# Low part of the expert weights on VectorE, the third norm's turn in bank 0, and batch 1's second layer in two halves

## The edit

Three things are done.

1. ACT no longer scales EWF in place: its rounding to float16 scales as it writes. The subtraction that leaves the low part goes from POOL's `tensor_tensor` to a `scalar_tensor_tensor` on DVE, (EWF x 64) less EW1, between `normed(0, 0)` and `gated(1)`; ACT's row 96 waits for DVE instead of POOL, and scales too.
2. `turn3(0)` writes bank 0 instead of bank 7, and waits for `gated(1)` (v_xr 2), the last reader of bank 0, which `turn2(1)` waited for ahead of it before.
3. `layer2b(1)` is cut into its two token tiles: the first is called behind `turn3(0)`, the second behind `heads(0)`, both ahead of `logits(0)`; before, both stood behind `logits(0)`. It no longer waits for XT3.

```diff
@@ tables @@
-        T3 = 7
+        T3 = 0
@@ up (tensor_program) @@
-                    pe.wait_ge(a_ew, 3)
+                    pe.wait_ge(a_ew, 2)
@@ layer2b @@
-                if b == 0:
-                    pe.wait_ge(a_silu, 4)
-                else:
-                    pe.wait_ge(a_xt3, 1)
@@ turn3 @@
                     bk = bank(T3)
-                    pe.wait_ge(a_xt2, 4)
+                    pe.wait_ge(v_xr, 2)
@@ tensor_program @@
             layer1b(0, range(4))
-            pe.wait_ge(a_ew, 2)
-            pe.wait_ge(v_xr, 2)
             turn2(1)
             layer2b(0, range(2))
             layer1b(1, range(4))
             turn3(0)
+            layer2b(1, (0,))
             heads(0)
+            layer2b(1, (1,))
             logits(0)
-            layer2b(1, range(2))
             for k in range(NP):
                 up(k)
@@ vector_program @@
             normed(0, 0, half(Y0, 0), half(XN, 0))
+            ve.wait_ge(a_ew, 1)
+            ve.scalar_tensor_tensor(out=EW1[64:98, :], in0=EWF[64:98, :], scalar=SC, in1=EW1[64:98, :],
+                                    op0=ALU.mult, op1=ALU.subtract).then_inc(v_ewl, 1)
             gated(1)
@@ scalar_program @@
             ac.wait_ge(l_ew, 16)
-            ac.activation(EWF[0:98, :], EWF[0:98, :], ACT.Copy, scale=SC).then_inc(a_ew, 1)
-            ac.wait_ge(a_ew, 1)
-            ac.activation(EW1[0:98, :], EWF[0:98, :], ACT.Copy).then_inc(a_ew, 1)
+            ac.activation(EW1[0:98, :], EWF[0:98, :], ACT.Copy, scale=SC).then_inc(a_ew, 1)
...
             turned2(1)
-            ac.wait_ge(g_ew, 1)
-            ac.activation(EW1[96:97, :], EWF[96:97, :], ACT.Copy).then_inc(a_ew, 1)
+            ac.wait_ge(v_ewl, 1)
+            ac.activation(EW1[96:97, :], EWF[96:97, :], ACT.Copy, scale=SC).then_inc(a_ew, 1)
@@ pool_program @@
             norm_root(0, 1)
-            po.wait_ge(a_ew, 2)
-            po.wait_ge(g_nrs, 2)
-            po.tensor_tensor(EW1[64:98, :], EWF[64:98, :], EW1[64:98, :], ALU.subtract).then_inc(g_ew, 1)
-            po.wait_ge(g_ew, 1)
             for b in range(B):
```

More of the change, by code:

```diff
@@ L228, in flamingo_kernel @@
          v_dr, v_pi, v_di, v_yi, v_yr, v_xr, v_y0, v_nst, v_nag, v_nep, v_xn, v_b2a, v_w2l, v_xt2l, v_s2l, v_s, v_x2, v_xt3, v_hf, v_hl, v_ts, v_max,
-         v_rd, v_rt, v_ex, v_wq, v_mul, v_ac, v_fin) = (sem("v_" + n) for n in (
+         v_rd, v_rt, v_ex, v_wq, v_mul, v_ac, v_ewl, v_fin) = (sem("v_" + n) for n in (
              "on", "hpz", "xrr", "one", "sc", "xst", "xag", "xep", "xa", "x1", "zst", "zag", "zep", "zg", "zn", "zp", "wnd", "taps", "xtl", "w1l", "s1l", "pr",
              "dr", "pi", "di", "yi", "yr", "xr", "y0", "nst", "nag", "nep", "xn", "b2a", "w2l", "xt2l", "s2l", "s", "x2", "xt3", "hf", "hl", "ts", "max",
-             "rd", "rt", "ex", "wq", "mul", "ac", "fin"))
-        g_zr, g_half, g_xrs, g_zrs, g_nrs, g_b2b, g_xb, g_x1, g_pi, g_di, g_dr, g_hh, g_hl, g_bo, g_xo, g_ew, g_ac = (
-            sem("g_" + n) for n in ("zr", "half", "xrs", "zrs", "nrs", "b2b", "xb", "x1", "pi", "di", "dr", "hh", "hl", "bo", "xo", "ew", "ac"))
+             "rd", "rt", "ex", "wq", "mul", "ac", "ewl", "fin"))
+        g_zr, g_half, g_xrs, g_zrs, g_nrs, g_b2b, g_xb, g_x1, g_pi, g_di, g_dr, g_hh, g_hl, g_bo, g_xo, g_ac = (
+            sem("g_" + n) for n in ("zr", "half", "xrs", "zrs", "nrs", "b2b", "xb", "x1", "pi", "di", "dr", "hh", "hl", "bo", "xo", "ac"))
         def third(b):
```

## The program it belongs to

```
x1 = layernorm(x)
y  = ffn1(x1) * conv(layernorm(z @ W_in))       # conv: rfft, product, irfft, every second row
y  = ffn2(y)                                    # layernorm, @W2a, silu, @W2b, + residual
x  = x + tanh(g_xattn) * y
h  = layernorm(x) @ Wm + bm                     # 8 heads of 32
w  = softmax(h_head @ expert_emb)               # 16 experts, the best 2 are kept
hm = gelu(h_head @ W1[e] + b1[e])               # 32 -> 128, for each expert e
x  = x + tanh(g_ffn) * (sum_e w_e (hm @ W2[e] + b2[e])) @ Wo + bo
```

## The kernel as it stood

| | us |
|---|---|
| median of 2 runs (165.19 to 165.31) | 165.25 |
| the profiled execution | 165.33 |
| its span on the slowest core, core 6 | 163.4 |
| spans of the 8 cores | 160.9 to 163.4 |

### Its profile

The page is one execution under the profiler, slowest core; times in us unless marked ns, Lnnn a source line. Parts: engine busy times, 40 slices in busy tenths (PEclk is TensorE's granted clock), DMA queues, the critical chain, the costliest instruction groups (busy, mean ns, idle before and its releaser), DMA issues.

```text
span 163.4 us, 2409 instructions; the slowest of 8 cores (160.9 to 163.4 us)
## 1 busy us (share of the span) xinstructions
PE 143.2 (88%) x860; PEld 70.6 (43%) x860; DVE 100.1 (61%) x205; ACT 96.7 (59%) x119; POOL 58.6 (36%) x49
## 2 busy tenths in 40 slices
PE   6999689999999469779589998964979999999993
PEld 1358537448888258567014532211122232322351
DVE  4017791999354872459991379999995333433372
ACT  3721475539102433549999788544265997799930
POOL 2006001901410920400130132864668365466650
PEclk9999959999999969999955999998799999999999
DMA  4799998100000000000000399922304999380001
GB/s 66 199 308 272 230 271 354 65 4 0 0 0 0 0 0 4 2 0 0 0 0 0 90 237 231 231 88 77 115 0 132 231 228 221 79 233 8 0 4 64
DMA packets 6546, 16.52 MB, mean 101 GB/s; under 512 B 1505, under 2 KB 2913, under 8 KB 6306
## 3 DMA queue, kind: packets, MB, share of 16 engines
q1 hardware_dynamic: 6534, 16.37, 38.1%
HBM read 15.58 MB, written 0.79 MB: 100 GB/s over the span
## 4 chain that ended last, share of the span: by engine, by line
PE 54%; DVE 23%; ACT 8%; DMA 5%; issue 4%; POOL 3%; SPq 1%; DVEq 0%; POOLq 0%
PE PS L334 13%; PE PS L350 11%; DMA X<-in_x 5%; PE PS L572 4%; PE PS L584 4%; DVE XN L656 3%; DVE XA L833 3%; PE PS L403 3%; ACT SPEC L1032 3%; PE PS L427 2%; PE PS L597 2%; PE PS L526 2%; POOL SM L1154 2%; PE PS L369 2%; PE PS L549 2%
## 5 line engine op out<-in xcount | busy, mean ns | idle before, releaser
L1032 ACT ACTIVATE SPEC<-PS 128x1024 f32<-128x1024 f32 x40 | 38.6, 1029 | 6.7 <-PE PS L334 6.0
L334 PE MATMUL PS<-TS,EW 98*128 98x512 f16 x124 | 35.0, 405 | 2.4 <-ACT SPEC L1032 2.4
L1208 POOL TENSOR_TENSOR W<-W,XA 128x512 f32<-128x512 f32 x18 | 23.2, 1291 | 16.9 <-DVE XA L833 15.9
L334 PEld LDWEIGHTS PS<-TS,EW 98*128 98x128 f16 x124 | 9.6, 99 | 34.5 <-ACT SPEC L1032 17.2
L350 PE MATMUL PS<-SPEC,E 128*32 128x512 f32 x152 | 21.3, 650 | 2.9 <-DVE XA L833 2.7
L1154 POOL TENSOR_TENSOR SM<-SM 128x2 f32<-128x2 f32 (+1 forms) x6 | 5.4, 903 | 40.1 <-DVE SM L671 27.9
L1208 POOL TENSOR_TENSOR W<-W,XT 128x512 f32<-128x512 f32 x10 | 12.8, 1277 | 9.1 <-DVE XT L833 8.6
L833 DVE SCALAR_TENSOR_TENSOR XA<-PS,CV,HW 128x512 f32<-128x512 f32 x10 | 7.4, 744 | 5.8 <-PE PS L350 5.8
L833 DVE SCALAR_TENSOR_TENSOR XA<-PS,CV,S 128x512 f32<-128x512 f32 x9 | 6.6, 746 | 6.1 <-PE PS L350 6.1
L1046 ACT ACTIVATE XT<-PS,CV 128x256 f32<-128x256 f32 x4 | 2.0, 561 | 12.2 <-PE PS L369 12.2
L1032 ACT ACTIVATE EWF<-PS 128x1024 f32<-128x1024 f32 x6 | 6.1, 1055 | 4.8 <-PE PS L334 4.8
(11 more groups left out here) (177 smaller groups left out, 265.6 us busy)
## 6 DMA issues: line engine op xcount, KB each, us to landing
S<-wtd SPq DMA_DIRECT2D x32, 128.0 KB, 3.1
HW<-wtd SPq DMA_DIRECT2D x32, 128.0 KB, 3.5
W<-in_w SPq DMA_DIRECT2D x2, 512.0 KB, 12.9
W<-in_w SPq DMA_DIRECT2D x1, 1024.0 KB, 18.9
EWF<-in_ew SPq DMA_DIRECT2D x1, 784.0 KB
E<-in_e SPq DMA_DIRECT2D x1, 640.0 KB, 21.1
CW<-in_cw SPq DMA_DIRECT2D x1, 512.0 KB, 6.4
X<-in_x SPq DMA_DIRECT2D x1, 512.0 KB, 8.8
```

The source lines that it names most:

```text
L334: m = pe.matmul(pre(k)[:, 512 * q:512 * q + 512], w, TS5[0:98, b, 2 * p + q, :, :].rearrange("p g n -> p (g n)"), start=True, stop=True)
L1032: ac.activation(HB[n % NH][p][:, :], pre(k), ACT.Gelu, scale=1.0 / (SC * SC)).then_inc(a_gelu, 1)
L1208: po.tensor_tensor(AC[b][:, :], AC[b][:, :], PR[n % 3][:, :], ALU.add).then_inc(g_ac, 1)
```

## On the chip

The kernel now needs 3.2% less time.

The changed kernel takes 159.80 us (median of 11 executions), the kernel before 165.14 on the same chip: a ratio of 0.968, 95% interval 0.965 to 0.971. Forecast were 161.0 in a range of 159.6 to 162.8, and faster. The sign, the mechanism and the range held; the gain was 5.3 us where the sum had 4.3, and that 1.0 us is what has to be accounted for.

The account below looks back on a forecast made before the run. The prediction took the slowest core's chain of waits through batch 0's path, with batch 1's held norm and PE's half clock, as the bound. -3.85 - 1.42 + 0.93 = -4.34 from 165.33 gave 161.0 us, range 159.6 to 162.8.

Parts of the forecast that it names:

- The stall goes: Batch 1's second norm, no longer held by POOL's subtraction, takes 0.73 us and PE's turn starts earlier: -3.85 us.
- The rival that it stays: Batch 1's norm waits for something other than POOL's pass and stays long: 166.3 us, chance 0.03.
- The clock stays up: Without PE's idle time, batch 1's turn and layer2b(0) run at full-clock prices: -1.42 us.
- DVE's pass: The new subtraction ahead of gated(1) takes 2.32 us, hidden before the gate with 0.7 to spare: 0.
- third rival: DVE's new pass runs at half throughput, 4.4 us, making the gate 1.4 late: 162.4 us, chance 0.05.
- ACT, bank 0 and the semaphores: One ACT pass over EWF goes, the row 96 pass stays covered, the third turn doesn't wait for bank 0: 0.
- The halves: Half of layer2b(1) between third turn and heads makes that stretch 4.31 us instead of 3.38: +0.93 us.
- The logits behind the second half: Logits after layer2b(1)'s second half give DVE RD 0.86 later, hidden behind ACT's table load: 0.
- All behind the heads moves along: After the heads, the chain of ACT, PE and DVE keeps its order and moves by the sum: 0.
- late drop: PE's clock falls in the gelu stage and again over batch 1's heads, costing 1.3 us: 162.3, chance 0.16.
- the case that core 6's lateness was chance: If core 6 is late only by chance, the time is that of a core like core 0: 159.8 us.

Follow-up runs that it names:

- e5: The kernel before with four unread float32 matmuls put in front of turn2(1), where TensorE stood idle, the norm still held; 162.63 us, ratio 0.984.
- e3: The changed kernel with the subtraction back on GpSimd, started behind batch 0's second norm, and ScalarE scaling EWF in place again; 160.52 us, ratio 0.969.
- e3b: The changed kernel with the subtraction back on GpSimd, but behind batch 1's second norm; 161.37 us, ratio 0.978.
- e4: The changed kernel with VectorE's pass over the expert weights made twice, the first result unread; 161.47 us, ratio 0.978.
- e1: The changed kernel with both halves of layer2b(1) put back behind the logits; 159.40 us, ratio 0.962.
- e8: The changed kernel with both halves of layer2b(1) behind the logits, plus unread float16 matmuls in the gelu stage and behind TensorE's first turn; 157.33 us, ratio 0.953.

## Looking back

### Why the prediction was right, and where its sizes were off

The points in the order of the sum:

- **The stall goes** (-3.85): right in cause and size. The hold was POOL's pass, and it was worth 3.81 (e5 against the change). The rival that it stays fell with e3 and e3b, where it can be moved about.
- **The clock stays up** (-1.42): right mechanism, size off. It was worth 2.13 us on the mean core. Two errors lie in it. I added turn and layer up as 0.65 + 3.67 = 4.32 us; the layer begins before the turn has ended, and the two took 4.11 (52.06 to 56.17). With the turn's start 0.1 closer to its norm's, second norm to third norm fell by 13.39 - 7.77 = 5.62 on core 6 itself, where the sum had 5.27. And I took core 6's rows for a time that is that of the slowest of eight: on cores 0 and 4 the clock was down for longer, and there the column fell by 6.8. These two and a late core 6 had set the time before.
- **DVE's pass** (0, with 0.7 to spare): right, 2.29 us and 0.73 left; e4 shows that the slack ends there. The half throughput of the third rival did not come.
- **ACT, bank 0 and the semaphores** (0): right. The pass over row 96 began at 53.91 and ended 2.1 us before the next silu; the third turn waited for its norm alone.
- **The halves** (+0.93): right in sign, 0.72 measured. Turn, half and heads took 4.10 instead of 4.31, since both parts ran on without a start of their own, 1.73 and 1.74.
- **The logits behind the second half** (0): right. HF to the first gelu is 6.66 us in every kernel of the table.
- **All behind the heads moves along** (0): not quite. It lost 0.4 us on the mean core. On core 6, the slowest of the profiled execution, it lost more: 15.49 instead of 14.28 in the gelu stage, the cost of the forecast's late drop, and 0.8 in the last column (71.67 for 70.87). There the chain holds a load of the weights that SP issues, with 5.38 us:

```profile
118.98 5.38 DMA S<-wtd
```

DVE waited 4.14 us for it; in the kernel before it waited 1.72 and 2.41 us for the same load on the two cores looked at. Why the wait was longest on this core in this execution was not tried.

The cost of the late drop fell on the slowest core, for which the forecast had 162.3, and the time was still 159.8. That is luck on this core. It reached batch 1's second norm 2.67 us earlier than in the profile before, for a cause that the change does not touch, and this covered what it lost further down: -2.67 - 5.62 + 0.70 + 1.21 + 0.80 = -5.58 us, against 163.4 - 157.9 = 5.5. Added up over the mean core the measured terms are -3.81 (hold) - 2.13 (clock) + 0.72 (halves) + 0.14 (gelu stage) + 0.23 (the rest) - 0.12 (ahead of the second norm) = -4.97 us, against 162.2 - 157.2 = 5.0. Over all executions that count the mean core gained 5.1 us and the slowest one 5.5 (163.5 to 158.0): the cores lie closer together now. That this comes from the long clock drops that are gone fits cores 0 and 4, and was not tested by itself.

The range held because it reached down to 159.6 for the case that core 6's lateness was chance, which it was: its early drop of the clock in the profile before was not there in the one after.

### What to carry to other kernels

Where an instruction takes many times what its twins take and ends with one of another engine, move the other engine's instruction before moving work between engines: a slot of that length, in which VectorE's instructions had one input in PSUM, was free here, and either engine could use it. When TensorE stands idle for some microseconds, its wait is only the first part of the price; read the clock of the stage behind it, on every core, for the time is that of the core where it stayed down longest. And an operation put ahead of the critical one to fill a gap costs about what it is longer than the gap: the heads' gap was 0.75 us, the half layer 1.73, and 0.72 was lost, as the heads behind it took 1.74 instead of 1.98.

### What was not expected of the hardware

- Matmuls that nobody reads are worth having where TensorE waits: 1.6% on the old kernel (e5), and from 0.962 to 0.953 on the best variant (e1 to e8). In the profiles of the nine kernels of the table the clock was always at one of two levels, 1.2 or 2.4 GHz.
- At half clock the first layer's matmuls take 0.46 us each and a pair 0.93 (9.27 us for 20), level with a gelu's 0.92, so PE seems just fast enough; yet batch 1's HF, which needs the turn and heads called between the pairs, comes 1.3 us late.
- POOL's pass took 4.1 to 4.2 us whether or not a VectorE instruction was held by it, and the held instruction's record holds its wait: 4.50 us in e5 for 0.73 us of work. A duration alone does not tell work from waiting.
